# Linear attention by key chunks against all queries of a tile, in row and column tiles of the array

## The chip, the cores and the metric

The kernel runs on the 8 cores of one Trainium2 chip, one batch element on each, with no traffic between the cores. The metric is the device time in microseconds of the slowest core. A profile is one execution, read here on its slowest core, core 5.

## The reference

```python
x = L0_attn_x                               # (8, 512, 128), f32
xn = _layernorm(x, axis=-1)
# linear attention: 16 heads of 8, B = 8, S = 512
v, q, k = xn@Wv+bv, elu(xn@Wq+bq)+1, elu(xn@Wk+bk)+1
def step(carry, qkv):                       # over the tokens
    s, z = carry
    s = s + einsum('bhd,bhm->bhdm', k_i, v_i)
    z = z + k_i
    return (s, z), einsum('bhd,bhdm->bhm', q_i, s) / (einsum('bhd,bhd->bh', q_i, z)[..., None] + 1e-06)
linear = values @ Wo + bo
# the other branch: 16 experts, each with q, k, v of width 64
rw = gating(xn)                             # softmax over the chosen experts
q, k, v = (einsum('bte,bted->btd', rw, einsum('btc,ecd->bted', xn, w)) for w in (q_proj, k_proj, v_proj))
attn = causal_softmax(q @ k.T / 8) @ v
mixed = attn[:, :, None, :] * rw[..., None]
return x + linear + einsum('bted,edc->btc', mixed, o_proj)
```

The token order makes the linear attention causal: token t sees the keys and values of tokens up to t, and its denominator is the product of its query with the sum of the keys up to t, within each head.

## The kernel before

**Tiles and stages.** A core's 512 tokens are four tiles of 128 (`NT`), a tile is four chunks of 32 (`CT`, `C`). Each engine has its own hand-written order of calls, at the end of its block, and the engines meet only through semaphores; an engine that waits holds everything behind it in its order. Functions of the same name in different blocks (`y_add`, `place_k`) are different instructions. The stages are: layer norm and gating; `project(0..2)` for q, k, v of the linear attention; 32 blocks `y(i, p)`, tile `i`, pair of experts `p`, three f16 products each (high and low halves), into three banks of PSUM in turn. ACT and POOL read half of them (`y_scale`, L560, then `y_add` on POOL, L389, through a ring of four buffers), DVE the others (`y_add`, L883). When all eight of a tile are added up, `y_finish(i)` on DVE gives `qkv` of the softmax branch. Then come, for each tile, `q_transpose`, `k_transpose`, the halves (`q_high`, `k_high_part` on ACT, `q_low`, `k_low_part` on DVE), `soft_scores`, `row_max`, `soft_exp`, `probs_transpose`, `probs_out`, `attend`, `mix` (DVE), `mixed_high` (ACT), `mixed_low` (POOL, L416) and `add_pairs` (PE, L1346). Tile 3 does its pairs in f32 from `mixed` itself. `output(i)` closes, and two DMAs store.

**The linear attention.** `linear_scores(i)` (L1200) makes, for each chunk, the scores of that chunk's keys with the same chunk's queries, for 4 places of keys (`k_places`) against 4 groups of queries (`q_groups`, filled by `group_q`), one 128x128 f32 matmul for each chunk. `mask_scores` keeps the past. `tile_states` (L1228) makes the state (keys times values, in f16 halves) of each tile, `mask_totals` keeps the blocks of the heads in it, `add_carry` on POOL sums them up. `chunk_states(i)` (L1219) makes the state of the first one, two and three chunks of a tile, masked by `mask_prefix`. `la_before` (L1248) multiplies the queries with the states of the earlier tiles and of the earlier chunks, `la_within` (L1267) adds the part of the own chunk, by 16 small column-tiled matmuls of the scores with `v_blocks`. The values carry a column of ones (`M1 = 9`), so the denominators come out of the same products. `la_guard`, `la_inverse`, `la_values` divide, `val_transpose` (L1283) and `keep_values` turn the result, `project_values` multiplies it with `Wo`.

**v_blocks** holds the values moved across partitions: half of the moves are eight DMAs of SP, the other half ACT copies (`spread_v`). SP's order behind the loads is: the eight moves, the store of the routing weights (`rw_rows`, when `keep_weights`, L551, is done), and four loads that spread them over the partitions (`rw_spread`, 512 KB each), which `mix` needs.

**The order on PE** is: `y(0, *)`, `y(1, 0)`, `k_to_tokens` (L1194), `y(1, 1..4)`, `tile_states`, `y(1, 5..7)`, `weights_transpose`, `y(2, 0..1)`, `linear_scores(0)` and `(1)`, and so on with a `chunk_states` or a transpose between the `y`, to `y(3, 7)`; then `soft_scores(2)`, `la_before` and `la_within` of the four tiles, with `probs_transpose`, `attend` and `add_pairs` between and behind them.

## Time and profile before

| | |
|---|---|
| median of 3 runs | 65.78 us (65.49 to 65.81) |
| the profiled execution | 66.36 us |
| its span, slowest core (5) | 64.2 us, granted TensorE clock 0.920 on the mean |
| its span, core 0 | 61.3 us, clock 1.000 |
| TensorE matmul busy | 56.5 us, 88% |
| VectorE busy | 49.6 us, 77% |
| GpSimd busy | 42.5 us, 66% |
| ScalarE busy | 37.8 us, 59% |

The span is the time from the first to the last instruction of one core; the execution's own time has 2.16 us more around it. Busy shares are means over the whole span. A row of the timeline has the start, the duration, the engine with the line, and in brackets the idle time of the engine before it with what ended it; matmuls overlap, so the step from one start to the next is what a matmul costs, not its duration.

### The profile page before, as it was taken

What the parts mean: (1) busy time and instruction counts of PE and PEld (TensorE: products, weight loads), DVE (VectorE), ACT (ScalarE), POOL (GpSimd) and SP (SyncE); (2) the same over time, 40 slices, a digit from 0 to 9 for tenths busy, and PEclk for the clock granted to TensorE, in tenths of its full rate; (3) what the DMA queues carried; (4) which work ended last, traced back from release to release, by engine and by line L of the source; (5) the groups of instructions that cost most, each with busy time, mean ns of one, the idle gap of its engine ahead of it and who ended that gap; (6) DMA issues with size and microseconds to landing.
All of it is one profiled execution on the core that took longest, in us unless ns stands there. A gap on an engine that the chain in (4) does not pass through costs nothing.

```text
span 64.2 us, 1602 instructions; the slowest of 8 cores (61.3 to 64.2 us)
## 1 busy us (share of the span) xinstructions
PE 56.5 (88%) x591; PEld 40.7 (63%) x591; DVE 49.6 (77%) x147; ACT 37.8 (59%) x93; POOL 42.5 (66%) x47
## 2 busy tenths in 40 slices
PE   4955994799999697994999999999999999999950
PEld 4944773343844153661956858666688689999930
DVE  2949762597449999999888999999989987808920
ACT  2510128875479958999980384888856395760000
POOL 6927952999707999879969968405489849094000
PEclk9999755555599999999999999999999999999999
DMA  0957999930001210000003989998200000000031
GB/s 0 216 27 262 286 297 336 336 111 9 0 0 25 33 29 6 0 0 0 5 20 68 152 184 227 222 224 185 55 10 0 0 10 0 0 0 0 5 119 44
DMA packets 4375, 5.62 MB, mean 88 GB/s; under 512 B 1408, under 2 KB 2560, under 8 KB 4368
## 3 DMA queue, kind: packets, MB, share of 16 engines
q1 hardware_dynamic: 4224, 5.43, 34.9%
q10 hardware_dynamic: 144, 0.10, 0.6%
q8 instruction: 4, 0.07, 0.4%
q14 instruction: 3, 0.02, 0.1%
HBM read 5.09 MB, written 0.29 MB: 84 GB/s over the span
## 4 chain that ended last, share of the span: by engine, by line
PE 61%; DVE 16%; DMA 12%; issue 3%; SPq 2%; ACT 2%
DMA stage<-w_in 12%; PE out_ps L1356 6%; PE g_ps L1211 6%; PE y_ps L1117 6%; PE g_ps L1117 5%; PE y_ps L1119 5%; PE y_ps L1118 5%; DVE acc_v L899 4%; PE g_ps L1342 4%; PE g_ps L1118 3%; PE g_ps L1119 3%; PE g_ps L1366 3%; DVE q_groups L852 3%; PE g_ps L1276 2%; DVE k_t L841 2%
## 5 line engine op out<-in xcount | busy, mean ns | idle before, releaser
L396 POOL TENSOR_TENSOR acc_s<-acc_s,y_tmp 128x384 f32<-128x384 f32 x13 | 13.5, 1037 | 7.9 <-ACT y_tmp L573 7.4
L573 ACT ACTIVATE y_tmp<-y_ps,rw 128x192 f32<-128x192 f32 x26 | 9.5, 430 | 3.5 <-PE y_ps L1119 3.4
L1117 PE MATMUL y_ps<-w_hi,xt_hi 128*128 128x384 f16 x32 | 10.9, 340 | 0.4 <-DVE acc_v L895 0.4
L1118 PE MATMUL y_ps<-w_lo,xt_hi 128*128 128x384 f16 x32 | 10.7, 333 | 0.0
L1119 PE MATMUL y_ps<-w_hi,xt_lo 128*128 128x384 f16 x32 | 10.6, 332 | 0.0
L421 POOL TENSOR_TENSOR mixed_lo<-mixed,mixed_hi 128x512 f16<-128x512 f32 x6 | 6.9, 1158 | 2.9 <-ACT mixed_hi L595 2.9
L899 DVE SCALAR_TENSOR_TENSOR acc_v<-y_ps,rw,acc_v 128x192 f32<-128x192 f32 x22 | 8.0, 407 | 0.9 <-PE y_ps L1119 0.9
L1129 PE MATMUL y_ps<-warm_bf 128*32 128x128 bf16 x64 | 7.1, 289 | 0.9 <-POOL warm_bf L352 0.9
L386 POOL TENSOR_TENSOR w_lo<-stage,w_hi 128x768 f16<-128x768 f32 x4 | 6.4, 1640 | 1.6 <-ACT w_hi L495 1.6
L1129 PEld LDWEIGHTS y_ps<-warm_bf 128*32 128x32 bf16 x64 | 5.9, 134 | 2.3 <-issue 1.2
L945 DVE TENSOR_TENSOR mixed<-rw_spread,g_ps 128x512 f32<-128x512 f32 (+1 forms) x10 | 5.4, 574 | 0.8 <-PE g_ps L1342 0.5
L1117 PEld LDWEIGHTS y_ps<-w_hi,xt_hi 128*128 128x128 f16 x32 | 3.2, 99 | 3.6 <-ACT y_tmp L573 1.1
L1211 PE MATMUL g_ps<-q_groups,k_places 128*128 128x128 f32 x32 | 4.2, 280 | 0.8 <-DVE k_places L846 0.8
L1211 PEld LDWEIGHTS g_ps<-q_groups,k_places 128*128 128x128 f32 x32 | 3.9, 192 | 1.3 <-DVE k_places L846 1.2
L1119 PEld LDWEIGHTS y_ps<-w_hi,xt_lo 128*128 128x128 f16 x32 | 3.2, 100 | 2.3 <-issue 0.3
L495 ACT ACTIVATE w_hi<-stage 128x768 f16<-128x768 f32 x4 | 3.4, 840 | 2.1 <-DMA stage<-w_in 1.9
L1356 PE MATMUL out_ps<-eo_hi,mixed_hi 128*128 128x128 f16 x24 | 4.2, 220 | 0.0
L1356 PE MATMUL out_ps<-eo_hi,mixed_lo 128*128 128x128 f16 x24 | 4.2, 219 | 0.0
L1356 PE MATMUL out_ps<-eo_lo,mixed_hi 128*128 128x128 f16 x24 | 4.2, 219 | 0.0
L573 ACT ACTIVATE acc_s<-y_ps,rw 128x192 f32<-128x192 f32 x8 | 2.9, 416 | 1.5 <-PE y_ps L1119 1.4
L1118 PEld LDWEIGHTS y_ps<-w_lo,xt_hi 128*128 128x128 f16 x32 | 3.2, 100 | 0.9
L595 ACT ACTIVATE mixed_hi<-mixed 128x512 f16<-128x512 f32 x6 | 3.5, 626 | 0.2 <-DVE mixed L945 0.2
(183 smaller groups left out, 151.5 us busy)
## 6 DMA issues: line engine op xcount, KB each, us to landing
rw_spread<-rw_rows SPq DMA_DIRECT2D x4, 512.0 KB, 9.6
stage<-w_in SPq DMA_DIRECT2D x4, 384.0 KB, 8.4
out_pack<-out_pack_in SPq DMA_DIRECT2D x1, 776.0 KB, 11.0
x<-x_in SPq DMA_DIRECT2D x2, 128.0 KB, 3.3
lin_pack<-lin_pack_in SPq DMA_DIRECT2D x1, 256.0 KB, 6.0
out<-out_sb SPq DMA_DIRECT2D x1, 192.0 KB, 2.1
v_blocks<-v_ones SPq DMA_DIRECT2D x8, 18.0 KB, 1.9
gate_pack<-gate_pack_in ACTq DMA_DIRECT2D x1, 99.0 KB, 3.2
```

The source lines that it names most:

```text
L386: g.tensor_tensor(w3_lo[:, part, :], stage[:, part, :], w3_hi[:, part, :], ALU.subtract)\
L396: g.tensor_tensor(acc_s[:, i, :, :], acc_s[:, i, :, :], y_tmp[:, count % TMP, :, :], ALU.add)\
L421: g.tensor_tensor(mixed_lo[:, i, pairs, :], mixed[:, i, pairs, :], mixed_hi[:, i, pairs, :], ALU.subtract).then_inc(mixed_lo_ready, 1)
L573: a_.activation(dst, bank[:, u * W3:(u + 1) * W3], ACT.Copy, scale=rw[:, i, 2 * p + u:2 * p + u + 1]).then_inc(y_read["S"], 1)
L899: v.scalar_tensor_tensor(out=acc_v[:, i, u, :], in0=y, scalar=weight_of, in1=acc_v[:, i, u, :], op0=ALU.mult, op1=ALU.add)\
L945: v.tensor_tensor(mixed[:, i, pairs, :], rw_spread[:, pairs, i * P:(i + 1) * P], attn_ps[:, 0:P].unsqueeze(1).broadcast_to([P, n, P]), ALU ...
L1117: t_.matmul(dst, lh, rh, start=True, stop=False)
L1118: t_.matmul(dst, lh, rl, start=False, stop=False)
L1119: last = t_.matmul(dst, ll, rh, start=False, stop=True)
L1129: t_.matmul(y_ps[0][0:C, 0:P], warm_bf[:, :], warm_bf[:, 0:1].broadcast_to([P, P]), start=True, stop=True)
L1211: last = t_.matmul(tile(score_ps[i], j), k_places[:, c, :, :].rearrange("p s t -> p (s t)"), q_groups[:, c, :, :].rearrange("p g t -> p (g ...
L1356: last = t_.matmul(out_place(i), lhs[:, i, p, :], rhs[:, p, :], start=(i == 0 and p == 0 and lhs is mixed_hi and rhs is eo_hi), stop=False ...
```

## The change

The layout of the linear attention is turned. The scores of one chunk of keys are made with the queries of that chunk and all later ones of the tile, so the states of chunks go: each tile has 20 f32 matmuls of 32 rows (four row tiles, each to its own bank). The result comes out transposed, from 20 f32 matmuls of 32 columns (four column tiles) and one with the carried state, so the transposes of the values go. The denominators come from a scan of the keys along the tokens (`sum_keys`), a product with the queries (`weigh_queries` on POOL), a matmul with the head mask, a reciprocal, a widening copy on POOL and four transposes. The value moves are now 16 DMAs of SP, in four groups set between the store and the spreads; ACT's copies go. Keys and states are f32 and not halves. Masks of the scores are halved and shared out (`mask_scores` on DVE the diagonal chunks, `copy_scores` on ACT the rest). The order of all engines is new.

```diff
-            for s in range(S4 // 2):
-                for j in range(CT):
-                    sp.dma_start(v_blocks[C * s:C * s + C, :, j, s, :, :], v_ones[C * j:C * j + C, :, s, :, :])\
-                      .then_inc(v_moved, 16)
             sp.wait_ge(rw_t_ready, 1)
             sp.dma_start(rw_rows, rw_t[:, :]).then_inc(rw_rows_stored, 16)
+            def move_values(s):
+                for j in range(CT):
+                    sp.dma_start(v_blocks[C * s:C * s + C, :, j, s, :, :], v_tok[C * j:C * j + C, :, s, :, :])\
+                      .then_inc(v_moved, 16)
+            sp.wait_ge(v_ready, 1)
+            sp.wait_ge(v_set, 1)
+            move_values(0)
+            move_values(1)
             sp.wait_ge(rw_rows_stored, 16)
...
                     sp.dma_start(rw_spread[u * HD:(u + 1) * HD, pairs, :],
                                  by_parity[u:u + 1, pairs, :].broadcast_to([HD, PAIRS // 2, T]))\
                       .then_inc(rw_spread_ready[n], 16)
+                move_values(2 + n)
...
+            def sum_keys():
+                dve.wait_ge(k_ready, 1)
+                v.tensor_tensor_scan(k_sum[:, :], k_t[:, :], k_t[:, :], 0.0, ALU.add, ALU.max).then_inc(k_sum_ready, 1)
...
                 for j in range(CT):
                     c = i * CT + j
-                    last = t_.matmul(tile(score_ps[i], j), k_places[:, c, :, :].rearrange("p s t -> p (s t)"),
-                                     q_groups[:, c, :, :].rearrange("p g t -> p (g t)"), start=True, stop=True)
+                    for n in range(G):
+                        rows = slice(C * n, C * n + C)
+                        keys = k_places[rows, c, :, :].rearrange("p s t -> p (s t)")
+                        dst = diagonals(g_ps[n], j)
+                        queries = q_t[rows, c * C:(c + dst.shape[1]) * C].rearrange("p (n t) -> p n t", t=C)
+                        last = t_.matmul(dst, keys, queries, start=True, stop=True)
+                    if j == 0:
+                        for n in range(G):
...
+                            t_.matmul(corner(g_ps[n]), keys, q_t[rows, (c + 3) * C:(c + 4) * C], start=True, stop=True)
...
             def tile_states():
-                pe.wait_ge(v_lo_ready, 1)
-                pe.wait_ge(k_tok_lo_ready, 1)
+                pe.wait_ge(v_ready, 1)
+                pe.wait_ge(k_tok_ready, 1)
+                pe.wait_ge(rw_t_ready, 1)
...
+            def la_tile(i):
+                pe.wait_ge(score_masked, 2 * i + 2)
+                pe.wait_ge(score_copied, 2 * i + 2)
                 if i == 0:
+                    pe.wait_ge(totals_masked, 1)
+                    pe.wait_ge(v_moved, 16 * S4 * CT)
                 if i:
+                    if i > 1:
+                        pe.wait_ge(carry_ready, i - 1)
+                    t_.matmul(tile(out_ps, i), carry[:, i - 1, :], tile(q_t, i), start=False, stop=False,
                               skip_group_check=True)
+                for j in range(CT):
+                    for n in range(G):
...
```

The new orders, as far as the prediction follows them (a name stands for its call):

```
PE    y(0,1) y(0,2) weights_transpose y(0,3) y(0,4) k_to_tokens y(0,5) y(0,6) y(0,7) tile_states y(1,0)
      denominators y(1,1) y(1,2) denominators_transpose y(1,3) y(1,4) linear_scores(0) y(1,5) y(1,6)
      linear_scores(1) la_tile(0) y(1,7) y(2,0) linear_scores(2) la_tile(1) y(2,1) y(2,2) linear_scores(3)
      la_tile(2) y(2,3) q_transpose(0) k_transpose(0) y(2,4) la_tile(3) y(2,5) soft_scores(0) y(2,6)
      project_values y(2,7) q_transpose(1) k_transpose(1) probs_transpose(0) y(3,0) y(3,1) soft_scores(1)
      attend(0) y(3,2) y(3,3) q_transpose(2) k_transpose(2) probs_transpose(1) y(3,4) y(3,5) soft_scores(2)
      attend(1) y(3,6) y(3,7) add_pairs(0,*) probs_transpose(2) attend(2) q_transpose(3) k_transpose(3)
      add_pairs(1,*) soft_scores(3) add_pairs(2,*) probs_transpose(3) attend(3) add_pairs(3,*)
ACT   y_scale(0,1) elu_relu(1) y_scale(0,2) keep_weights y_scale(0,4) y_scale(0,5) place_k(0) place_k(1)
      y_scale(0,7) k_tokens y_scale(1,1) spread_denominators y_scale(1,3) copy_scores(0,*) y_scale(1,5)
      copy_scores(1,*) y_scale(1,7) copy_scores(2,*) y_scale(2,1) copy_scores(3,*) cast_masks y_scale(2,3)
      q_high(0) k_high_part(0) eo_high y_scale(2,5) soft_exp(0) y_scale(2,7) ... y_scale(3,7)
      mixed_high(1,*) probs_out(2) q_high(3) k_high_part(3) mixed_high(2,*) soft_exp(3) probs_out(3)
DVE   values y_add(0,3) elu(0) elu(1) sum_keys y_add(0,6) place_k(2) place_k(3) y_add(1,0) y_sum_v(0)
      guard_denominators invert_denominators y_add(1,2) mask_totals mask_scores(0,*) y_add(1,4) y_finish(0) ...
      y_add(3,6) y_sum_v(3) y_finish(3) invert_sums q_low(3) k_low_part(3) mix(2,*) row_max(3) ... mix(3,*)
POOL  y_add(0,0) y_add(0,1) weigh_queries y_add(0,2) y_add(0,3) residual widen_denominators y_add(1,0)
      y_sum_s(0) add_carry(1) y_add(1,1) add_carry(2) y_add(1,2) y_sum_s(1) eo_low y_add(2,0) y_add(2,1)
      y_add(2,2) y_sum_s(2) y_add(3,*) y_sum_s(3) mixed_low(0,*) mixed_low(1,*) mixed_low(2,*)
```

## Rows read from the trace of the kernel before

**Rows 1.** The page: its first line, and TensorE's line of part 1.

```profile
span 64.2 us, 1602 instructions; the slowest of 8 cores (61.3 to 64.2 us)
...
PE 56.5 (88%) x591; PEld 40.7 (63%) x591; DVE 49.6 (77%) x147; ACT 37.8 (59%) x93; POOL 42.5 (66%) x47
```

**Rows 2.** Timeline of PE, core 5: start, duration, line, tiles, count, idle before.

```profile
22.50 0.66 PE L1197 MATMUL g_ps<-gate_pack,k_t 128*128 128x128 f32 x4 [0.54 <-DVE k_t L841]
...
30.39 2.05 PE L1211 MATMUL g_ps<-q_groups,k_places 128*128 128x128 f32 x16 [0.83 <-DVE k_places L846]
...
41.34 0.23 PE L1117 MATMUL g_ps<-v_hi,k_tok_hi 32*128 32x144 f16 x1
...
42.11 0.33 PE L1117 MATMUL y_ps<-w_hi,xt_hi 128*128 128x384 f16 x1
...
42.60 0.33 PE L1117 MATMUL y_ps<-w_hi,xt_hi 128*128 128x384 f16 x1
...
45.77 0.33 PE L1119 MATMUL y_ps<-w_hi,xt_lo 128*128 128x384 f16 x1
...
47.07 0.52 PE L1260 MATMUL g_ps<-carry,q_t 128*128 128x144 f32 x2
...
48.20 0.44 PE L1335 MATMUL g_ps<-gate_pack,probs 128*128 128x128 f32 x2
```

**Rows 3.** Chain that ended last, by time: start, its share of time, what.

```profile
51.20 0.40 PE g_ps L1276 x32
...
54.59 0.44 PE g_ps L1288 x4
55.03 1.34 PE out_ps L1356 x24
...
57.70 0.95 PE g_ps L1342 x8
...
60.00 1.85 PE g_ps L1366 x16
```

**Rows 4.** Timeline of DVE, core 5: the two `elu`.

```profile
19.70 1.34 DVE L841 SCALAR_TENSOR_TENSOR q_t<-elu_e,elu_r 128x512 f32<-128x512 f32 x1
20.96 1.48 DVE L841 SCALAR_TENSOR_TENSOR k_t<-elu_e,elu_r 128x512 f32<-128x512 f32 x1
```

**Rows 5.** Timeline of ACT, core 5: the first `y_scale`, and `keep_weights`.

```profile
18.06 0.73 ACT L573 ACTIVATE acc_s<-y_ps,rw 128x192 f32<-128x192 f32 x2 [1.21 <-PE y_ps L1119]
...
30.86 0.57 ACT L554 ACTIVATE rw_t<-out_ps 16x512 f32<-16x512 f32 x1
```

**Rows 6.** Timeline of SP; landings of moves, spreads, and the last two spreads.

```profile
18.17 5.18 SPq L327 DMA_DIRECT2D v_blocks<-v_ones  x8
31.45 0.35 SPq L331 DMA_DIRECT2D rw_rows<-rw_t  x1
33.09 3.02 SPq L337 DMA_DIRECT2D rw_spread<-rw_rows  x4
...
DMA to landing us min/median/max: 1.8/1.9/2.0
...
DMA to landing us min/median/max: 7.1/9.6/12.1
...
DMA to landing us min/median/max: 10.4/11.3/12.1
```

**Rows 7.** Groups by line and form, POOL: form, count, busy us, mean ns.

```profile
L396 POOL TENSOR_TENSOR acc_s<-acc_s,y_tmp 128x384 f32<-128x384 f32 x13 | 13.5, 1037 | 7.9 <-ACT y_tmp L573 7.4
...
L421 POOL TENSOR_TENSOR mixed_lo<-mixed,mixed_hi 128x512 f16<-128x512 f32 x6 | 6.9, 1158 | 2.9 <-ACT mixed_hi L595 2.9
...
L414 POOL TENSOR_TENSOR eo_lo<-out_pack,eo_hi 128x1024 f16<-128x1024 f32 x1 | 2.1, 2125 | 0.5 <-ACT eo_hi L588 0.5
```

**Rows 8.** Stretches: busy of five engines, granted clock, DMA; core 5, then core 0.

```profile
8.00:17.50 9.50, 8.34 (x56) 4.98 (x56) 5.46 (x34) 6.03 (x11) 7.39 (x6) 0.50 0.57 184
...
14.00:16.00 2.00, 0.81 (x6) 0.30 (x5) 1.79 (x7) 2.00 (x7) 1.98 (x2) 1.00 0.05 18
```

More of the change, by code:

```diff
@@ L672, in _ @@
             probs_out(2)
-            soft_exp(3)
-            keep_values()
+            q_high(3)
+            k_high_part(3)
             mixed_high(2, 0)
             mixed_high(2, 1)
+            soft_exp(3)
             probs_out(3)
@@ L1038, in _ @@
             elu(1)
+            sum_keys()
             y_add(0, 6)
-            group_q(2)
+            place_k(2)
+            place_k(3)
             y_add(1, 0)
             y_sum_v(0)
-            k_tokens_low()
+            guard_denominators()
+            invert_denominators()
             y_add(1, 2)
+            mask_totals()
+            mask_scores(0, 0)
+            mask_scores(0, 1)
             y_add(1, 4)
-            mask_totals()
-            place_k(2)
+            y_finish(0)
@@ L1195, in k_to_tokens @@
                 pe.wait_ge(k_ready, 1)
[L1196 removed]
+                for i in range(NT - 1):
                     last = t_.transpose(tile(b_ps, i), tile(k_t, i), ident)
@@ new lines, in linear_scores, with denominators @@
+                    if j == 0:
+                        for n in range(G):
+                            rows = slice(C * n, C * n + C)
+                            keys = k_places[rows, c, :, :].rearrange("p s t -> p (s t)")
+                            t_.matmul(corner(g_ps[n]), keys, q_t[rows, (c + 3) * C:(c + 4) * C], start=True, stop=True)
+                last.then_inc(score_ready, 1)
+            def denominators():
+                pe.wait_ge(qz_ready, 1)
+                pe.wait_ge(k_tok_ready, 1)
+                pe.wait_ge(out_w_loaded, 16)
+                for i in range(NT):
+                    last = t_.matmul(b_ps[:, i * H:(i + 1) * H], tile(qz, i),
+                                     head_mask.rearrange("p (h m) -> p h m", m=M)[:, :, 0], start=True, stop=True)
+                last.then_inc(den_ready, 1)
@@ L1231, in tile_states @@
                 for i in range(NT - 1):
-                    state(out_ps[:, i * VW:(i + 1) * VW], i, P, totals_ready if i == NT - 2 else None)
+                    last = t_.matmul(tile(out_ps, i), k_tok[:, i, :], v_tok[:, i, :, :, :].rearrange("p s m g -> p g s m"),
+                                     start=True, stop=True)
+                last.then_inc(totals_ready, 1)
             def weights_transpose():
-                pe.wait_ge(totals_masked, 1)
                 pe.wait_ge(rw_ready, 1)
@@ L1390, in _ @@
             y(0, 2)
+            weights_transpose()
             y(0, 3)
             y(0, 4)
+            k_to_tokens()
             y(0, 5)
@@ L1395, in _ @@
             y(0, 7)
+            tile_states()
             y(1, 0)
-            k_to_tokens()
+            denominators()
             y(1, 1)
             y(1, 2)
+            denominators_transpose()
             y(1, 3)
             y(1, 4)
-            tile_states()
+            linear_scores(0)
             y(1, 5)
             y(1, 6)
+            linear_scores(1)
+            la_tile(0)
             y(1, 7)
-            weights_transpose()
             y(2, 0)
+            linear_scores(2)
@@ L1408, in _ @@
+            la_tile(1)
             y(2, 1)
-            linear_scores(0)
-            linear_scores(1)
             y(2, 2)
-            chunk_states(0)
-            chunk_states(1)
+            linear_scores(3)
+            la_tile(2)
             y(2, 3)
+            q_transpose(0)
+            k_transpose(0)
             y(2, 4)
-            linear_scores(2)
-            k_transpose(0)
+            la_tile(3)
             y(2, 5)
+            soft_scores(0)
             y(2, 6)
-            q_transpose(0)
+            project_values()
@@ L1421, in _ @@
             y(2, 7)
-            chunk_states(2)
-            linear_scores(3)
             q_transpose(1)
+            k_transpose(1)
+            probs_transpose(0)
             y(3, 0)
-            soft_scores(0)
             y(3, 1)
-            k_transpose(1)
-            chunk_states(3)
+            soft_scores(1)
+            attend(0)
             y(3, 2)
             y(3, 3)
+            q_transpose(2)
+            k_transpose(2)
+            probs_transpose(1)
             y(3, 4)
-            soft_scores(1)
@@ L1465, in _ @@
             add_pairs(2, 0)
             add_pairs(2, 1)
+            probs_transpose(3)
+            attend(3)
             add_pairs(3, 0)
```

457 lines of the change are left out of this document (188 added, 269 removed).

## The prediction

> **What bounds the kernel now.** The page first: TensorE is busy for 88% of the span [rows 1]. The timeline of PE then says what kind of bound that is: it waits 0.54 us for `k_t` at 22.5 us and 0.83 us for `k_places` at 30.4 us [rows 2], and from there to its last matmul, 61.85 us [rows 3], no row of PE has an idle time. In that stretch, matmuls taken away would be time taken away, if the new order keeps PE as full. PE ends `y(3, 7)` at 46.1 us [rows 2] (45.77 + 0.33); I call this point Y. Behind it PE has 15.75 us of work, most of it the linear attention, and that work hides two slow chains: POOL's `mixed_low` (1.16 us each, six of them [rows 7]) and the softmax of the last tile. Output and store take 64.2 - 61.85 = 2.35 us more. The profiled execution took 66.36 us, 2.16 over its span; the median of the runs is 0.58 below that.
>
> **PE's own work.** Start-to-start steps: one `y` 0.49 us (42.11 to 42.60); 16 records of `linear_scores` 2.05; `chunk_states` of one tile 0.77 (41.34 to 42.11) and up; tile 1 of the linear attention 1.13 (47.07 to 48.20) [rows 2]; four transposes 0.44, eight records of f32 matmuls of 128 columns (four matmuls, as in `attend(3)` or `project_values`) 0.95, 24 f16 pair matmuls 1.34, the last four pairs 1.85 [rows 3]. Removed: scores 4 x 0.95 = 3.8, chunk states 4 x 0.85 = 3.4, states of a tile 0.6, linear attention 3.9, value transposes 0.44, one key transpose 0.1: 12.2. Added per tile are 20 f32 score matmuls (16 and 4 corners) in four row tiles and 20 value matmuls in four column tiles, each set 1,280 columns. Column tiles do overlap: 32 records (16 matmuls) of 36 columns take 0.40 us [rows 3], where 576 columns one after another would be 1.06. Full overlap costs 320 columns, which at the 0.236 us (0.95 / 4) of a 128-column f32 matmul [rows 3] is 0.59 us; no overlap is 2.36 us. Value matmuls are the same kind as those that overlapped, so 0.6 (0.85 with the carry); row tiles stand in no row, so 0.59 to 2.36, taken 0.65 since they also go to four banks. Added: 2.6 + 3.2 + tile states 0.7 + denominators 0.5 + their transposes 0.44 = 7.4. Net -4.8, with row tiles that don't overlap +2.0. The Trainium skill (TensorEngine Tiling (Array Packing), Key Properties) says that different tiles run loads and matmuls in parallel but that a change of tiling mode drains the array. By the first half the scores are 0.6; by the second each of the eight changes into and out of tiles costs something more. No row of before isolates that drain.
>
> **Where the order leaves PE waiting.** PE's net gain counts only if nothing else ends last, so I follow the queues of core 5. Its timeline to `y(0, 2)`, 18.35 us, is the same. (1) `weights_transpose` 0.44, `y(0, 3)`, `y(0, 4)`: 19.8. Now comes `k_to_tokens`, which stood behind `y(1, 0)`. `k_t` needs `elu(0)` and `elu(1)`, 1.34 and 1.48 us [rows 4], behind a `y_add(0, 3)` that starts 0.4 later: 22.7. PE stands 2.9 us, and everything in its queue with it. (2) `tile_states` now waits for `k_tokens`, which on ACT is behind `y_scale(0, 5)` (possible at 23.8), two `place_k` and `y_scale(0, 7)`. By 0.62 a `y_scale` [rows 5] and 0.6 for 512 elements (0.57 [rows 5]) that is 26.9; PE arrives at 24.6 and stands 2.3. (3) The denominators go PE, DVE (after `y_add(1, 0)`, whose data are late: 28.3 to 29.95), POOL's `widen` (1.0; between half and one times its 1.04 add [rows 7]), PE: 31.05, where PE stands 1.4. The scan itself (DVE, 512 elements; between an `elu` and half of one, 0.7 to 1.5, taken 1.2) ends at 23.9 and `weigh_queries` at 25.4, before `denominators` is due at 28.1. So it is hidden here, by wait (2). Then `linear_scores(0)` 32.5, `y(1, 5)`, `y(1, 6)`, `linear_scores(1)` to 35.0. DVE loses `group_q`, `k_tokens_low`, masks of prefixes and has gaps of its own, ACT about breaks even; neither saving is on the path. The two fills taken from the start (`q_groups` on DVE, `v_ones` on POOL) are over before the input lands, on which both engines wait; I take nothing for them, and at most a few tenths were that cover gone.
>
> **The wait that decides.** `la_tile(0)` waits for all 16 moves of values (`v_moved`, 256). Eight moves now take SP 5.18 us to issue, 0.65 each, four spreads 3.0 less gaps, the store 0.35 [rows 6]. `keep_weights` is now early: ACT at 18.06 + two `y_scale`, `elu_relu(1)` and itself = 20.5. SP then: store 20.85; moves 0 and 1 to 26.0; two spreads to 27.3; four moves to 29.9; two spreads to 31.2; last four moves to 33.8. A move lands 1.9 after its issue began [rows 6], so 35.0 if nothing is ahead of it. But ahead are 2 MB of `rw_spread` on the same queue. The four landed 7.1 to 12.1 us after their issues [rows 6], the last one 14.1 after the first began. With the later pair delayed by four moves, the end of the spreads is between 37.2 (first landing at 40.2, last at 47.2, so 2.33 for each of the four at full flow, from 26.0 + 1.9 on) and 40.1 (26.0 + 14.1). I take 39.4 for the last moves, nearer to the second, which is a row of the same four transfers. PE would be ready at 35.0, so another 4.4 of standing; the earlier waits (1) to (3) are thereby free, the moves are late anyway.
>
> From `la_tile(0)` to Y PE has 17 `y` 8.3, two scores 1.3, linear attention 3.15, projection 0.9, six transposes 0.66, three soft scores 0.8, three probability transposes 0.33, three `attend` matmuls 0.7: 16.2. In it, POOL holds `y_finish(2)`: `eo_low` (2.1) now waits for `eo_high`, which is behind `k_high_part(0)`, and ahead of three adds (1.04) and a sum of half the size, 0.6 [rows 7], so `q_transpose(2)` waits 1.3. Five more short waits (`la_values`, key halves 1 and 2, `soft_exp(1)`, `probs_out(1)`) come to 2.6 by the same steps. Y = 39.4 + 16.2 + 3.9 = 59.5.
>
> **Behind Y** no linear attention covers anything. `add_pairs(0, 1)` needs `y_scale(3, 7)`, POOL's add, sum and two `mixed_low`: Y + 4.8 [rows 5, 7]; with its matmuls, transposes, `probs_out(2)` and `attend(2)`: Y + 7.2. From there: transposes and halves of q and k 1.1, two mixes 1.25, the second `mixed_low(2, 1)` at 4.65, its pairs 0.65, `probs_transpose(3)` 0.44, `probs_out(3)` 0.75, `attend(3)` 1.0, `mix(3, 0)` 0.55, last pairs 1.85: 10.0 with handovers. PE ends at Y + 17.2, where it was Y + 15.75 [rows 2, 3]. Of its 17.2 PE works for 9.0. The saved work there is turned into standing.
>
> **The sum.** 59.5 + 17.2 + 2.35 = 79.05 us of span, against 64.2: +14.85. 66.36 + 14.85 = 81.2 profiled, and 80.6 for the median.
>
> **Rivals.** (a) The moves pass the spreads: they are 128-byte pieces, and rings may finish early. `la_tile(0)` starts at 35.05, D falls away: 80.6 - 4.4 = 76.2. Against: of the spreads the two issued first land before the two issued last, which take 10.4 to 12.1 us though they are the same size [rows 6]. If the short waits ahead of Y go as well, 72.3. (b) The clock falls in the long standing. Core 5 was granted 0.50 from 8 to 17.5 us; core 0 kept 1.00 from 14 to 16 us with PE busy 0.81 of 2.00 [rows 8], so one gap of a microsecond does not do it, and how a gap of 4 does is not shown. About ten microseconds at 1.2 GHz, as in core 5, add 5, some of it hidden by other engines: 84 to 85.6. The Trainium skill (TensorE: Matmul & The Clock Gate, Part 1: The HAM clock gate) has the idle state at half rate, and by that rule this case is the likely one after such a wait. (c) Faster: PE stays the bound. Its work from 17.2 us is 26.9 to Y and 9.0 behind it, span 17.2 + 35.9 + 2.35 = 55.5, median 57; with only the tail behind Y as above, Y = 44.1, span 63.65, median 65.2. This decides if the values are in place by 28.4 us (44.6 - 16.2) and PE stands under 0.5 us ahead of Y. For it: 4.8 us less PE work and a freer DVE. Against: SP alone needs 13.3 us of issues from 20.5 on. (d) The row tiles don't overlap: +1.7 a tile, of which two tiles are behind `la_tile(0)`: 84.
>
> **How the numbers follow.** Forecast 80.6: 0.52. (a) with its lower form 0.22; (b) 0.12; (c) 0.05 faster and 0.02 no change; (d) 0.07. The range reaches from 73, which takes (a) at 76.2 and most of its shorter form, to 84.5. Half a per cent is about what a measurement of this kernel can tell from no change. Faster 0.05, same 0.02, slower 0.93.
>
> **What would show it.** `la_tile(0)`'s first matmul with a long idle time released by DMA `v_blocks`, near 39 us on a core like core 5; idle of 2 to 3 us before `k_to_tokens` and `tile_states`; PE waiting on POOL `mixed_lo` right behind `y(3, 7)`; `attend(3)` and the last pairs each after an idle time; score matmuls of a tile in 0.65 us. Wrong if PE shows no wait on `v_blocks`, if Y comes before 50 us, or if the spreads land within 8 us of their first issue.

## The result, and the profile of the changed kernel

The changed kernel takes 97.43 us (97.17 to 97.64, four runs) where the kernel before took 65.63 us beside it (65.07 to 65.81, four runs): a ratio of 1.483, 95% interval 1.476 to 1.490. I had forecast 80.6 us, 73.0 to 84.5. Slower was right; the size was 16.8 us short, and the time lies outside my range. Medians take in every run, ratios only those in which no die of the chip ran slow at a lower clock, so a ratio can differ a little from the quotient of two medians.

The page of the slowest core, 3, answers to [rows 1]; the third line is the granted clock by fortieths of the span.

```profile
span 95.8 us, 1817 instructions; the slowest of 8 cores (84.3 to 95.8 us)
...
PE 73.6 (77%) x695; PEld 52.5 (55%) x695; DVE 45.4 (47%) x141; ACT 36.7 (38%) x90; POOL 42.0 (44%) x47
...
PEclk9999999956955599855559999985579579965555
```

TensorE is no longer the bound (77% busy where it was 88%), and yet it is busy for longer than before, 73.6 us against 56.5. The clock line says why: half of the span after its first fifth is at or near half speed.

The timeline of PE, core 3, answers to [rows 2]. These are its waits behind `y(0, 2)` of over half a microsecond, and the last matmul of `y(3, 7)`, which is my point Y.

```profile
19.89 0.90 PE L1169 MATMUL g_ps<-gate_pack,k_t 128*128 128x128 f32 x3 [2.34 <-DVE k_t L831]
24.84 1.58 PE L1221 MATMUL out_ps<-v_tok,k_tok 128*128 128x128 f32 x6 [1.44 <-issue]
40.83 0.56 PE L1250 MATMUL out_ps<-scores,v_blocks 128*32 128x96 f32 x8 [3.61 <-DMA v_blocks<-v_tok]
62.45 0.33 PE L1278 MATMUL g_ps<-gate_pack,qkv 128*128 128x128 f32 x1 [0.83 <-DVE qkv L894]
64.72 0.66 PE L1314 MATMUL g_ps<-gate_pack,probs 128*128 128x128 f32 x2 [1.83 <-DVE mixed L924]
...
70.40 0.52 PE L1091 MATMUL y_ps<-w_hi,xt_lo 128*128 128x384 f16 x1
...
74.60 0.29 PE L1335 MATMUL out_ps<-eo_hi,mixed_hi 128*128 128x128 f16 x1 [3.67 <-POOL mixed_lo L426]
78.52 0.94 PE L1321 MATMUL g_ps<-probs_t,qkv 128*128 128x128 f32 x6 [0.58 <-ACT probs_t L600]
83.07 0.23 PE L1335 MATMUL out_ps<-eo_hi,mixed_hi 128*128 128x128 f16 x1 [1.57 <-POOL mixed_lo L426]
86.98 2.07 PE L1321 MATMUL g_ps<-probs_t,qkv 128*128 128x128 f32 x8 [0.69 <-ACT probs_t L600]
89.57 3.78 PE L1342 MATMUL g_ps<-out_pack,mixed 128*128 128x128 f32 x16 [0.51 <-DVE mixed L924]
```

Nearly every wait of the forecast is there, and none of those is longer than forecast; only the 1.83 us ahead of `probs_transpose(1)`, behind DVE's `mix`, was not in it by name. What differs is the work between them: `attend(3)` takes 2.07 us and the last four pairs 3.78, where eight records took 0.95 and these sixteen 1.85 in [rows 3]. The stretches of the same core show it (duration, busy time of five engines, granted clock, DMA share, GB/s), beside [rows 8]:

```profile
37.00:41.00 4.00, 0.39 (x16) 0.31 (x13) 1.86 (x5) 0.98 (x2) 1.14 (x2) 0.88 0.42 66
41.00:45.00 4.00, 4.00 (x66) 2.64 (x61) 0.00 (x0) 0.73 (x2) 0.95 (x1) 0.50 0.00 0
45.00:50.00 5.00, 5.00 (x76) 3.72 (x76) 1.97 (x5) 1.46 (x4) 0.64 (x2) 0.50 0.01 3
50.00:57.00 7.00, 7.00 (x148) 5.44 (x147) 3.96 (x12) 4.73 (x14) 1.34 (x1) 0.98 0.02 4
...
86.00:96.00 10.00, 6.15 (x26) 5.26 (x24) 2.54 (x8) 0.60 (x1) 0.00 (x0) 0.50 0.09 26
```

TensorE stands for 3.6 of the 4 us from 37 on, and the 9 us of full work that follow are granted 0.50. The same happens behind the other waits: 0.70 and 0.62 from 20 to 31 us, and 0.50 to the end from 86 us on.

The other engines: the two `elu` on DVE [rows 4] come first, then the scan with 1.90 us; SP's issues [rows 6]; the groups of POOL [rows 7].

```profile
18.36 1.48 DVE L831 SCALAR_TENSOR_TENSOR k_t<-elu_e,elu_r 128x512 f32<-128x512 f32 x1
19.87 1.90 DVE L842 TENSOR_TENSOR_SCAN k_sum<-k_t 128x512 f32<-128x512 f32 x1
```

```profile
18.27 0.34 SPq L320 DMA_DIRECT2D rw_rows<-rw_t  x1
18.74 5.14 SPq L324 DMA_DIRECT2D v_blocks<-v_tok  x8
23.92 1.29 SPq L336 DMA_DIRECT2D rw_spread<-rw_rows  x2
25.26 2.79 SPq L324 DMA_DIRECT2D v_blocks<-v_tok  x4
28.09 1.26 SPq L336 DMA_DIRECT2D rw_spread<-rw_rows  x2
29.40 2.94 SPq L324 DMA_DIRECT2D v_blocks<-v_tok  x4
```

```profile
L395 POOL TENSOR_TENSOR acc_s<-acc_s,y_tmp 128x384 f32<-128x384 f32 x13 | 14.2, 1095 | 19.9 <-ACT y_tmp L567 19.4
...
L426 POOL TENSOR_TENSOR mixed_lo<-mixed,mixed_hi 128x512 f16<-128x512 f32 x6 | 7.1, 1204 | 3.7 <-ACT mixed_hi L589 3.7
...
L419 POOL TENSOR_TENSOR eo_lo<-out_pack,eo_hi 128x1024 f16<-128x1024 f32 x1 | 2.1, 2132 | 9.9 <-ACT eo_hi L582 9.9
```

SP issues in the order and at about the pace of the forecast: the store ends 2.2 us earlier (18.61 against 20.85), the last four moves 1.5 us earlier (32.34 against 33.8). `la_tile(0)` still starts at 40.83: a move now lands up to 9.8 us after its issue, where it took 1.8 to 2.0 in [rows 6]. POOL's operations cost what they did; it only waits more (19.9 us against 7.9 for the adds).

### The profile page after: what moved, and what is told of

It reads as the page before. It is cut to its first block, busy times and chain, and to the rows that moved or that the text cites. A ratio compares the mean times of both kernels' runs of the same rounds, so it can differ in the third digit from the quotient of the medians.

```text
span 95.8 us, 1817 instructions; the slowest of 8 cores (84.3 to 95.8 us)
## 1 busy us (share of the span) xinstructions
PE 73.6 (77%) x695; PEld 52.5 (55%) x695; DVE 45.4 (47%) x141; ACT 36.7 (38%) x90; POOL 42.0 (44%) x47
## 3 DMA queue, kind: packets, MB, share of 16 engines
q1 hardware_dynamic: 5376, 5.54, 26.1%
## 4 chain that ended last, share of the span: by engine, by line
PE 39%; DMA 19%; SPq 16%; ACT 8%; POOL 6%; DVE 4%; issue 3%; POOLq 1%; DVEq 0%
SPq L324 10%; DMA stage<-w_in 10%; DMA v_blocks<-v_tok 9%; PE out_ps L1335 4%; PE y_ps L1089 4%; PE g_ps L1321 4%; PE out_ps L1250 4%; PE g_ps L1342 4%; PE y_ps L1091 4%; PE y_ps L1090 4%; PE g_ps L1190 3%; SPq L336 3%; POOL mixed_lo L426 2%; DVE mixed L924 2%; PE g_ps L1314 2%
## 5 line engine op out<-in xcount | busy, mean ns | idle before, releaser
L395 POOL TENSOR_TENSOR acc_s<-acc_s,y_tmp 128x384 f32<-128x384 f32 x13 | 14.2, 1095 | 19.9 <-ACT y_tmp L567 19.4
L1090 PE MATMUL y_ps<-w_lo,xt_hi 128*128 128x384 f16 x32 | 13.5, 423 | 0.0
L1089 PE MATMUL y_ps<-w_hi,xt_hi 128*128 128x384 f16 x32 | 13.5, 421 | 0.0
L1091 PE MATMUL y_ps<-w_hi,xt_lo 128*128 128x384 f16 x32 | 13.4, 418 | 0.0
L857 DVE TENSOR_TENSOR scores<-g_ps,gate_pack 128x256 f32<-128x256 f32 x8 | 3.4, 425 | 14.1 <-PE g_ps L1190 13.5
L1250 PE MATMUL out_ps<-scores,v_blocks 128*32 128x96 f32 (+2 forms) x128 | 4.4, 282 | 3.6 <-DMA v_blocks<-v_tok 3.6
L1335 PEld LDWEIGHTS out_ps<-eo_hi,mixed_hi 128*128 128x128 f16 x24 | 2.8, 116 | 6.9 <-POOL mixed_lo L426 6.9
L1190 PEld LDWEIGHTS g_ps<-q_t,k_places 32*128 32x128 f32 x128 | 5.2, 220 | 2.3 <-issue 1.8
L541 ACT ACTIVATE scores<-g_ps 128x384 f32<-128x384 f32 x8 | 3.9, 492 | 6.5 <-PE g_ps L1190 6.4
L1190 PE MATMUL g_ps<-q_t,k_places 32*128 32x96 f32 (+2 forms) x128 | 6.2, 316 | 0.1
L1250 PEld LDWEIGHTS out_ps<-scores,v_blocks 128*32 128x32 f32 x128 | 3.5, 155 | 4.2 <-issue 3.9
```

The costliest lines, as they stand in the source:

```text
L395: g.tensor_tensor(acc_s[:, i, :, :], acc_s[:, i, :, :], y_tmp[:, count % TMP, :, :], ALU.add)\
L1089: t_.matmul(dst, lh, rh, start=True, stop=False)
L1090: t_.matmul(dst, lh, rl, start=False, stop=False)
L1091: last = t_.matmul(dst, ll, rh, start=False, stop=True)
L1190: last = t_.matmul(dst, keys, queries, start=True, stop=True)
L1250: last = t_.matmul(dst[:, 0:width].rearrange("p (n t) -> p n t", t=C), v_blocks[:, i, j, :, :, n].rearrange("p s m -> p (s m)"), rhs, star ...
```

## The experiments

Three things were open: how much of the time is the clock and how much the waits themselves; what the row and column tiles cost; and whether the new form is dear in itself or only in this order. Unless said otherwise each kernel computes the whole of the reference; times are medians.

**e1: all sixteen moves ahead of the spreads.**

```diff
-            move_values(0)
-            move_values(1)
+            for n in range(4):
+                move_values(n)
...
-                move_values(2 + n)
```

> All 16 value moves are issued ahead of the four spreads, nothing else differs from the changed kernel (97.4 us). Theory queue (the last moves wait behind the spreads, and what hangs on that wait is paid twice, as idle time and as half clock after it): the first matmul of la_tile(0) comes without idle time, near 36 to 37 us instead of 40.8, TensorE is granted 1.00 from there on to its next long wait, and the time falls by 3.6 + about 4 us to 88 to 91. Rival (the moves are late because of SP's own issues): la_tile(0) moves by under 1 us, time 96 to 98. Rival (the tail sets the end whatever happens here): la_tile(0) is early but the time stays above 95.

Measured: 94.35 us (93.79 to 96.67), ratio 1.435 [1.417, 1.453], not 88 to 91. The wait for the values is gone, `la_tile(0)` starts at 37.53 without idle time on core 4, so the spreads had been holding the moves. But 3 us later TensorE stands again, inside `la_tile(1)`, in front of an instruction that waits for nothing:

```profile
40.69 0.49 PE L1241 MATMUL out_ps<-q_t,carry 128*128 128x128 f32 x2
44.58 0.56 PE L1249 MATMUL out_ps<-scores,v_blocks 128*32 128x96 f32 x8 [3.40 <-issue]
```

All eight cores show this, with 1.75 to 4.14 us. In the DMA view of 38 to 41 us only q1 runs, the queue of SP's transfers, and its packets fill the 16 DMA engines (a share of 107.3%); the next packet of the instruction queue (q8) appears in the microsecond from 41 on:

```profile
q1 hardware_dynamic: 94, 0.17, 93.4%
q8 instruction: 1, 0.02, 8.3%
```

In windows of 0.2 us the packet stands at 41.9, and TensorE goes on at 44.58. On all eight cores it goes on 2.4 to 3.0 us after this packet, whenever that comes (38.9 to 42.0 us). This points to the packet and not to the instruction in front of which TensorE stands.

One standstill went and another came, and with it the half clock: 45 to 50 us had a mean of 0.75. e5 takes this up.

**e2: the wait for the values filled with work.** Ahead of `la_tile(0)`'s wait stand 62 matmuls (128x128, bf16) whose results nobody reads.

```diff
                     pe.wait_ge(totals_masked, 1)
+                    fill(62, out_ps[0:C, 0:P], True)
                     pe.wait_ge(v_moved, 16 * S4 * CT)
```

> The changed kernel with 62 small bf16 matmuls (128 columns, 0.055 us each) into a free bank just ahead of la_tile(0)'s wait for the moves: PE works through the 3.6 us instead of standing, and the matmuls compute nothing that is used. Theory clock (it is the standing that takes the clock, and the half clock that costs): granted clock about 1.0 from 41 to 50 us instead of 0.50, PE's work in that stretch 9 us shorter by a third, time 92 to 94. Rival (waits alone): 97 to 98, no change.

Measured: 90.98 us (90.68 to 93.34), ratio 1.383 [1.365, 1.401]. No wait of the kernel was taken away and work was added, and the kernel is 6.4 us faster, more than the 3.4 to 5.4 that I expected. The stretches of core 7:

```profile
37.00:41.00 4.00, 3.99 (x88) 3.96 (x89) 2.85 (x8) 1.48 (x4) 1.69 (x2) 1.00 0.21 34
41.00:57.00 16.00, 15.66 (x317) 12.23 (x315) 7.94 (x21) 8.92 (x26) 5.79 (x5) 1.00 0.02 4
```

The clock of 0.50 behind the wait is gone. So the wait for the values cost 3.61 us of standing and some 6 us of slow work behind it.

**e4: scores row tile by row tile.** The changed kernel turns through the four row tiles from one score matmul to the next; here each row tile's four come in a row.

```diff
-                for j in range(CT):
-                    c = i * CT + j
-                    for n in range(G):
+                for n in range(G):
+                    for j in range(CT):
+                        c = i * CT + j
```

> The changed kernel with the 16 score matmuls of a tile ordered row tile by row tile (all four of one row tile, then the next), not around the four row tiles. It measures what the row tiles overlap. In the changed kernel a tile's scores take 1.15 to 1.25 us at full clock where I had taken 0.65. Theory partial overlap: by group they take 2.1 to 2.4 us, +1 us a tile, time 98 to 103. Rival (no overlap at all, the matmuls are short of something else such as weight loads): 1.15 to 1.3 us as now, time 97 to 98.

Measured: 105.38 us, with a wide spread (102.76 to 109.58), above my 98 to 103. At half clock a tile's scores take 5.54 us (31.67 to 37.21), against 2.29 (44.09 to 46.38) in the changed kernel. Row tiles do overlap, by a factor of 2.4. Since the time mixes this with the clock, I repeated the edit later in a quiet order (e9).

**e3b: nine waits filled.** The same filling ahead of `k_to_tokens`, `tile_states`, the values, `q_transpose(2)`, `probs_transpose(1)`, `add_pairs(0, 0)`, `add_pairs(2, 0)`, `attend(3)` and the last pairs: 306 small matmuls. (A first form, e3, gave no time: one of its fills wrote a PSUM bank that ACT was still reading, with nothing to order the two.)

```diff
+            fill(40, b_ps[0:C, 3 * P:4 * P], True)
             k_to_tokens()
...
             y(3, 7)
+            fill(62, out_ps[0:C, 3 * P:4 * P])
             add_pairs(0, 0)
```

> After's order and its whole computation, with dependent-free 128x128 bf16 matmuls (results unused) standing on TensorE ahead of nine of its waits: k_to_tokens, tile_states, the wait for the values that are moved, q_transpose(2), add_pairs(0, 0), add_pairs(2, 0), attend(3) and the last pairs. They do no work of the kernel and take no wait away; they only keep TensorE busy. Theory (the granted clock is what the waits cost beyond their own length: after has a mean of 0.77 on its slowest core, and e2 with one such cover gave back 6.4 us): the clock stays at 1.00 nearly throughout (mean over 0.95), the tail is some 17 to 19 us, and the time 80 to 84 us, which is what the forecast had without the clock. Rival 1 (the waits alone, and work that got longer for another reason, make the time): over 88 us whatever the clock. Rival 2 (the clock falls for another cause than an idle TensorE): a mean clock under 0.85 in spite of the cover.

Measured: 87.27 us (86.82 to 88.03), ratio 1.344 [1.325, 1.363]. The mean clock is 1.00 on five cores and 0.94 to 0.96 on three. Against 97.43 us this gives the clock about 10 us of the loss: 10.2 by the medians, 9.1 by the ratios. It may be more, since the filling also runs over the end of some waits and three cores still lose some clock. The time is 3 us above my bracket, so something besides the clock was also undersized. Core 7, at 1.00 throughout, allows a comparison with the steps of the forecast:

The first value matmul, the end of `y(3, 7)` and the last pairs in its timeline of PE:

```profile
39.83 0.40 PE L1256 MATMUL out_ps<-scores,v_blocks 128*32 128x96 f32 x8 [1.04 <-DMA v_blocks<-v_tok]
...
62.59 0.33 PE L1091 MATMUL y_ps<-w_hi,xt_lo 128*128 128x384 f16 x1
...
79.09 2.05 PE L1348 MATMUL g_ps<-out_pack,mixed 128*128 128x128 f32 x16
```

| us | forecast | after, core 3 | e3b, core 7 |
|---|---|---|---|
| `la_tile(0)` starts | 39.4 | 40.83 | 39.83 |
| from there to Y | 20.1 | 30.09 | 23.09 |
| Y to PE's end | 17.2 | 22.43 | 18.22 |
| output and store | 2.35 | 2.45 | 2.56 |
| span | 79.05 | 95.8 | 83.7 |

**e5: spreads only behind the last scores.** e1, plus one wait on SP. If the standstill in `la_tile(1)` is an instruction packet behind the spreads, it must go.

```diff
             sp.wait_ge(rw_rows_stored, 16)
+            sp.wait_ge(score_masked, 2 * NT)
```

> As e1 (all sixteen moves of values stand ahead of the four spreads of rw_rows on SyncE's queue), and the spreads are issued only when the last scores are masked (score_masked at 8). In e1 TensorE stood still for 1.75 to 4.1 us inside la_tile(1) on every core, with no semaphore to wait for, while the spreads filled the DMA engines and its next packet of instructions was on its way. Theory (that packet stands behind the spreads): the stretch inside la_tile(1) is gone (under 0.5 us), the time is 2 to 5 us under e1's 94.35, if mix(0, 0) doesn't then wait for the spreads; a stretch of that kind may show later, at the next packet of instructions behind the spreads. Rival (it is the row or column tiles' own cost, or the carry matmul's): the same 2 to 4 us stand inside la_tile(1) again.

Measured: 90.54 us (90.00 to 91.08), ratio 1.390 [1.370, 1.411], 3.8 us under e1 (3.0 by the ratios). `la_tile(1)` runs through:

```profile
41.38 0.49 PE L1242 MATMUL out_ps<-q_t,carry 128*128 128x128 f32 x2
41.80 0.40 PE L1250 MATMUL out_ps<-scores,v_blocks 128*32 128x96 f32 x8
```

The instruction packet now moves at 37.9 us, 0.3 ahead of `la_tile(0)` (38.22); in e1 it came 4.4 us after `la_tile(0)` (37.53). The price is as foreseen: the spreads land late and `mix(0, 0)` holds TensorE for 5.68 us at 61.9 us. The rival (the tiles' or the carry's own cost) is out. That the packet waited behind the spreads' bytes is read from these times; no row shows the queue itself.

**e6: the changed kernel's instructions in an order like before's.** Nothing is added or taken away. The products `y` run ahead, a tile's scores stand two products apart behind `y(1, 7)`, the moves go ahead of the spreads, and the four `la_tile` and `project_values` stand behind `y(3, 7)` as cover; ACT, DVE and POOL follow. TensorE's order, in part:

```diff
             y(1, 7)
+            linear_scores(0)
             y(2, 0)
...
             y(3, 7)
+            soft_scores(2)
+            la_tile(0)
+            la_tile(1)
+            probs_transpose(1)
+            la_tile(2)
+            attend(1)
+            la_tile(3)
             ...
+            project_values()
+            soft_scores(3)
             add_pairs(0, 0)
```

> Every instruction of after, none added or taken away, in another order on each engine: the y products run ahead as in the kernel before, the scores of a tile stand two or more products apart behind y(1, 7), the sixteen moves go ahead of the spreads, and la_tile(0) to la_tile(3) and project_values stand behind y(3, 7), where they cover the waits for mixed_lo. Theory (the time of after is lost to waits and to the clock that they bring down, not to the new form of the linear attention): TensorE's own work is about that of before less some 2 us (scores at 1.2 us a tile instead of 0.65, so 7.2 - 4.8 = 2.4 off its gain), y(3, 7) ends at 45 to 48 us, clock at 1.00 from 18 us to there, and the time is 63 to 69 us. Rival (the form itself is dear: row and column tiles, placing of keys, f32 tile matmuls): 75 us or more even in this order. If it comes out under 65 us, it beats both kernels.

Measured: 72.24 us (71.39 to 75.83), ratio 1.104 [1.083, 1.125]. The order alone gives back 25.2 of the 31.8 us that the change cost. It is above the 63 to 69 of the theory and below the 75 of the rival. On the slowest core, 3, one large piece is left: the standstill of e1 in another place, with five microseconds of half clock behind it. Of the others only core 0 has it (2.73 us). On cores 3 and 0 the packet moves at 37.9 and 37.3 us, and TensorE goes on 2.6 and 2.8 us later, as in e1. Core 3:

```profile
37.42 0.67 PE L1188 MATMUL g_ps<-q_t,k_places 32*128 32x96 f32 x12
40.54 1.06 PE L1188 MATMUL g_ps<-q_t,k_places 32*128 32x64 f32 x12 [2.46 <-issue]
```

**e7: e6 with the spreads first.** `la_tile(0)` now has until 46 us, so the moves can be last, and the spreads' bytes are through before the instruction packet is due.

```diff
+            sp.wait_ge(rw_t_ready, 1)
+            sp.dma_start(rw_rows, rw_t[:, :]).then_inc(rw_rows_stored, 16)
             sp.wait_ge(rw_rows_stored, 16)
...
+            for n in range(4):
+                move_values(n)
```

> As e6, but the four spreads of rw_rows are issued ahead of all sixteen moves (weights_transpose and keep_weights are back at after's places, so that the rows are there), so that their bytes have passed before TensorE asks for its next packet of instructions at about 36 us; the moves have until 46 us, since la_tile(0) stands behind y(3, 7). In e6 TensorE stood still for 2.46 us inside linear_scores(3) with nothing to wait for, and then ran at half clock for 5 us, which cost some 2.5 us more. Theory (the standstill is the packet behind the spreads, the half clock its consequence): both are gone, the clock is 1.00 from 18 us on, and the time is 72.24 less some 5, so 66 to 68 us. Rival (the standstill belongs to the row tiles or to their number of instructions): it stands again in linear_scores(3), and the time stays at 71 to 73 us.

Measured: 70.29 us (70.14 to 72.79), ratio 1.079 [1.071, 1.087]. No core stands in `linear_scores(3)` without something to wait for, and on core 3 the packet moves in the microsecond from 34 on. The standstill and its half clock are gone, as expected. The gain was 1.9 us by the medians and 1.7 by the ratios, with an interval of 1.5 either way and e7 run on another chip than e6. It is not the 5 of the sum, since in e6 only two cores had stood and the other six had spans of 66.4 to 68.3 us already. Cores 0, 2 and 4 run at 1.00 throughout with spans of 66.0 to 67.5 us, so the clock has nothing more to give here.

**e8: e7 with its short waits covered.** `sum_keys` behind `y_add(1, 0)`, the denominators' transposes and each tile's scores one product later, `project_values` ahead of `attend(2)`.

```diff
-            denominators_transpose()
             y(1, 7)
+            denominators_transpose()
+            y(2, 0)
             linear_scores(0)
...
+            project_values()
             attend(2)
-            project_values()
```

> As e7, with the short waits that were left in e6 covered (1.04 us on the read of y(1, 0) behind sum_keys, 0.59 and 0.29 at the denominators' transpose and the first scores, 0.46 at the last scores, 0.58 and 0.39 at attend(2) and add_pairs(0, 0)): sum_keys behind y_add(1, 0), scores one product later and denominators_transpose behind y(1, 7), project_values ahead of attend(2). Theory (TensorE is again the bound, so each of these waits counts in full): 2 to 3 us under e7, 63.5 to 66 us, near or under before. Rival (VectorE and the chain of mixed_low behind y(3, 7) set the end, so covering waits ahead of it moves them only): within 1 us of e7.

Measured: 71.30 us (69.87 to 71.57), ratio 1.075 [1.066, 1.084]. The rival holds: the ratios, 1.075 and 1.079, don't tell it from e7. The waits of 0.77, 0.58 and 0.39 us went, and in their place TensorE waits 2.41 us on DVE's `k_low` at 45.7 us, where masks of the last scores and halves of the keys now meet.

**e9: e4's edit in e7's order.** The diff is that of e4.

> As e7, where the clock stays at 1.00, with the 20 score matmuls of a tile issued row tile by row tile instead of turning through the four row tiles (e4's edit, there measured at half clock: about 5.6 us a tile against 2.3). Theory (row tiles overlap in part, by a factor of some 2.4): a tile's scores take 2.6 to 3.1 us at full clock instead of 1.25, four tiles cost 5.5 to 7.5 us more, TensorE is the bound there, so the time is 75 to 78 us against e7's 70.3. Rival (row tiles overlap as fully as forecast and something else fills the 1.25 us): four times 1.25, 5 us a tile and over 83 us. Rival (no overlap): within 1 us of e7.

Measured: 88.18 us (87.30 to 88.35) beside 65.56 before. First e7 (core 0), then e9 (core 7), each with the scores of tile 0 and the product behind them, all at full clock:

```profile
28.07 0.48 PE L1188 MATMUL g_ps<-q_t,k_places 32*128 32x96 f32 x8 [0.29 <-ACT den_t L545]
...
29.32 0.34 PE L1087 MATMUL y_ps<-w_hi,xt_hi 128*128 128x384 f16 x1
```

```profile
28.81 0.93 PE L1188 MATMUL g_ps<-q_t,k_places 32*128 32x96 f32 x7 [0.29 <-ACT den_t L545]
...
31.79 0.34 PE L1087 MATMUL y_ps<-w_hi,xt_hi 128*128 128x384 f16 x1
```

1.25 us against 2.98: the factor of 2.4 again, and 6.9 us for four tiles, inside what the first theory gave. The whole time is 11 us more than that, and the reason is not a wait. Core 7 of e9:

```profile
28.00:37.00 9.00, 8.60 (x95) 7.04 (x93) 3.30 (x9) 4.06 (x11) 4.43 (x7) 0.97 0.92 151
37.00:44.00 7.00, 7.00 (x46) 5.97 (x45) 1.71 (x6) 1.37 (x4) 0.00 (x0) 0.50 0.00 0
```

TensorE was busy for 8.60 of 9 us, with two tiles' scores that used one row tile at a time, and then the clock fell to 0.50 without a wait. All eight cores have 0.50 or 0.52 from 37 to 44 us, where e7 kept 1.00 with the same instructions in the other order.

**e10: tile states from values as they lie.** The three matmuls of `tile_states` read each value 16 bytes from the next; here they read them side by side. The states come out with their columns in another order, so this kernel doesn't compute the reference; it is there for the one step.

```diff
-                    ... v_tok[:, i, :, :, :].rearrange("p s m g -> p g s m"),
+                    ... v_tok[:, i, :, :, :],
```

> As e7, with the values of tile_states streamed as they lie in v_tok (contiguous) instead of by groups (each element 16 bytes from the next); its columns, and so the carried part of the output, stand in another order. In e7 the three matmuls take 1.34 us from start to start (22.73 to 24.07 on core 0), where four transposes of the same width take 0.49 and the forecast had 0.7. Theory A (the spaced reads of the moving side cost it): 0.7 to 0.8 us. Theory B (it is what three f32 matmuls of this shape cost with their weight loads, whatever the order of the values): 1.2 to 1.4 us again. The time as a whole changes by under 1 us either way.

The timeline of PE, core 4:

```profile
22.43 0.83 PE L1219 MATMUL out_ps<-v_tok,k_tok 128*128 128x128 f32 x6
23.22 1.06 PE L1202 MATMUL g_ps<-out_pack,qz 128*128 128x16 f32 x8
```

0.79 us from start to start where e7 had 1.34: theory A, the spaced reads cost 0.55 us. (Its only run took 74.05 us, with one core at a mean clock of 0.906; the other seven span 65.1 to 66.9.)

**e11: score matmuls with narrow weights.** Same matmuls, same columns streamed, same row tiles, but 32 weight columns instead of 128. Three quarters of the scores are left out, so this kernel doesn't compute the reference either.

```diff
-                        keys = k_places[rows, c, :, :].rearrange("p s t -> p (s t)")
+                        keys = k_places[rows, c, 0, :]
...
-                        last = t_.matmul(dst, keys, queries, start=True, stop=True)
+                        last = t_.matmul(dst[0:C], keys, queries, start=True, stop=True)
```

> As e7, but each score matmul has only the 32 keys of place 0 as its weights and writes 32 rows instead of 128, so three quarters of the scores are left out; the number of matmuls, their columns and the row tiles stay. In e7 20 score matmuls with weights of 128 columns take 1.25 us from start to start and 20 value matmuls with weights of 32 columns 0.83, with the same columns streamed. Theory A (the wide weight loads of the row tiles, 0.19 us each in the records of the loads, are what the scores cost above the values): the scores of a tile fall to 0.75 to 0.9 us. Theory B (row tiles overlap worse than column tiles whatever they load): 1.1 to 1.3 us again. The time falls by about 1.5 us under A and stays under B.

The timeline of PE, core 4, with the scores of tile 0 and the product behind them:

```profile
28.77 0.37 PE L1188 MATMUL g_ps<-q_t,k_places 32*32 32x96 f32 x8 [0.29 <-ACT den_t L545]
...
29.48 0.34 PE L1087 MATMUL y_ps<-w_hi,xt_hi 128*128 128x384 f16 x1
```

0.71 us a tile instead of 1.25: theory A. The edit also has each matmul write 32 rows of PSUM instead of 128, which it doesn't tell apart from the narrower load. The records of weight loads, first e7's, then e11's:

```profile
L1188 PEld LDWEIGHTS g_ps<-q_t,k_places 32*128 32x128 f32 x128 | 4.5, 186 | 2.4 <-DVE scores L855 1.8 <-issue 0.6
```

```profile
L1188 PEld LDWEIGHTS g_ps<-q_t,k_places 32*32 32x32 f32 x128 | 2.7, 105 | 3.2 <-DVE scores L855 2.3 <-issue 0.9
```

A load took 186 ns with 128 columns and 105 with 32. The only run took 69.46 us against e7's 70.29, less than the 1.5 us expected: TensorE got some of it back as longer waits on the copies of the scores (0.68 us at 33.3).

## Why the prediction was right and wrong

**Right: what bounds whom.** The direction and its reason held: the values arrive late, and behind Y nothing covers the slow chains. `k_to_tokens` stood 2.34 us (forecast 2.9), `tile_states` 1.44 (2.3), `la_tile(0)` 3.61 and started at 40.83 (4.4, at 39.4), `add_pairs` behind `mixed_lo` 3.67, and `mixed_lo` held the pairs a second time with 1.57. "The last moves queue behind the spreads" was right too, as e1 shows: rival (a) is out. The scan cost more than my bounds (1.90 us, against 0.7 to 1.5) and stayed hidden.

**Partly luck: 39.4 us.** Two errors stand behind it and partly cancel. TensorE came to `k_to_tokens` 2.2 us before my 19.8 (17.55, which is 19.89 less 2.34); core 3 had its full clock up to 18 us, where core 5, from which I had counted, had 0.50 from 8 to 17.5. And the last moves were in place 8.5 us after their last issue (40.83 less 32.34), not 5.6 (39.4 less 33.8).

**Wrong: the clock as a rival that falls once.** This is the larger of the two steps that put the time out of the range. I gave rival (b) 0.12 and priced it as one stretch behind one wait, at 3.4 to 5 us. The trace shows half clock behind three groups of waits (20 to 31 us, 41 to 50, 63 to 78 in part) and at the end, and e3b puts it at about 10 us; e2 shows a single wait of 3.6 us costing 6.4 on top. By the Trainium skill (TensorE: Matmul & The Clock Gate, Part 1: The HAM clock gate), idleness brings the half rate back; this trace agrees, with 0.39 us of work in the 4 us ahead of the stretch at 0.50. Standing isn't the only thing that brings it, as e9 shows. I had cited the rule and then treated the likely case as the side case. Once the forecast itself says that TensorE stands 2 to 4 us in five places, the half clock belongs in the main sum.

**Wrong: PE's own work, -4.8 us.** The clock alone doesn't explain the miss: e3b's core 7, at 1.00 throughout, spans 83.7 us where my sum had 79.05, which by the same steps (2.16 more, 0.58 less) is 85.3 and still above 84.5; a little of that may be the filling itself. In e7's core 0, at full clock, from start to start: scores 1.25 a tile (forecast 0.65), value matmuls 0.83 (46.53 to 47.36; forecast 0.6) and a carry 0.32 to 0.42, tile states 1.34 (0.7), denominators 0.83 (0.5), their transposes 0.49 (0.44). Added in all: 5.0 + 3.3 + 1.1 + 1.3 + 0.8 + 0.5 = 12.0 us, where I had 7.4. With my 12.2 taken away the net is about nothing, and the busy time says much the same: the two kernels' core 0, both at clock 1.00, first before, then e7:

```profile
17.00:44.00 27.00, 25.19 (x222) 16.29 (x220) 25.86 (x58) 21.10 (x60) 20.23 (x20) 1.00 0.40 85
44.00:61.30 17.30, 14.87 (x269) 13.37 (x257) 11.64 (x29) 7.13 (x16) 8.49 (x9) 1.00 0.06 18
```

```profile
17.00:47.00 30.00, 25.53 (x304) 17.00 (x308) 24.71 (x58) 20.61 (x58) 21.80 (x21) 1.00 0.44 81
47.00:66.00 19.00, 15.62 (x282) 13.81 (x274) 11.40 (x24) 6.67 (x15) 8.57 (x9) 1.00 0.05 16
```

41.15 us of TensorE against 40.06: the new form costs it 1.1 us more instead of 4.8 less. What failed is counting columns alone. The scores are 2.4 of the 4.6 us that were missing, the value matmuls 0.9, the tile states 0.6, of which e10 explains nearly all by the spaced reads. My row for "four tiles overlap" had narrow weights and 36 columns; the scores have weights of 128 columns, and e11, with narrow ones, has 0.71 us for 1.25. Rival (d), no overlap at all, is out by e9. By the Trainium skill (TensorE: Matmul & The Clock Gate, Part 2, Step-by-step: what each phase is for) the time of a weight load goes with its columns, whatever its rows; the loads here agree in direction, with 186 against 105 ns for four times the columns, though not in proportion. I take from it that a row tile saves columns of queries, but not the load.

**Smaller misses.** Wait (3), 1.4 us at `denominators_transpose`, is not on core 3: TensorE, at half clock, came there after `den_wide` was ready. In e3b's core 7, at full clock, it is 0.71. From `la_tile(0)` to Y the forecast had 20.1 and e3b measured 23.09, of which two tiles' scores account for 1.2 and four value tiles for 0.9; the other 0.9 stays open. Behind Y it had 17.2 against 18.22. The sentence that most of the 15.75 us behind Y was linear attention is a misreading: by the sum's own terms (15.75 less the 9.0 that stay) it was at most 6.75.

**Where the 31.8 us are.** Order 25.2 (e6), of which about 10 would be the clock by e3b, if its share is the same there; the spreads across the instruction packet some 2 (e7); the rest, 4.7 us at e7, is 1.1 us more work and, on core 0, 3.6 us more idle time behind 17 us (7.85 against 4.24 us: 49.00 less 41.15, and 44.30 less 40.06). That this idle time belongs to the form was not shown; e8 only shows that moving it once didn't end it. No order of the new form that I ran beats the kernel before.

## What to carry to other kernels

When a forecast has TensorE standing for microseconds, price the work behind each standstill at the half clock in the main sum, and compare orders of work before judging a new form of it: here the order cost 25 us, and the form in the best order that I found 4.7. Price small f32 matmuls by their weight loads and by how their operands lie too, not by columns streamed alone. Leave slack between a core's bulk transfers and the moment when its instruction stream needs its next packet.

## What the runs showed of the hardware that I had not expected

- TensorE can stand for 1.75 to 4.14 us in front of an instruction that waits for nothing, while a core's own bulk transfers fill the DMA engines, and it goes on 2.4 to 3.0 us after its next instruction packet has moved (e1, e6); the standstill goes when the transfers are moved in time, later (e5) or earlier (e7).
- Useless matmuls in a wait made the kernel 6.4 us faster (e2), nine such places about 10 us (e3b).
- The granted clock fell to 0.50 with TensorE busy for 8.60 of the 9.00 us before, when its score matmuls used one row tile at a time (e9).
- Four f32 row tiles with 128 weight columns overlap 2.4 times when turned through, at full and at half clock alike (2.98 to 1.25 us; 5.54 to 2.29).
- Three f32 matmuls that stream 128 columns read 16 bytes apart took 1.34 us (e7), and 0.79 with the columns side by side (e10).
